# Earlier weights, earlier scores, and a unit between the last tiles of a three-stage transformer kernel

## The diff under test

Three places are changed. The shared weights are loaded once the last mixture tile that reads the overwritten part (tile 11 of 16) has done its up product, and no longer behind all of them. The scores of the last attention chunk are computed at the end of the chunk before, ahead of its `turn_late`. Unit 12's two up products go between the last choice tiles, unit 13's and the down of unit 12 follow; unit 12 then uses PSUM banks 6 and 7. ScalarE's and VectorE's programs keep their order.

```diff
         def up_bank(b):
-            return 4 if isinstance(b, int) and b >= SH_G else 1
+            if b == SH_G:
+                return 6
+            return 4 if isinstance(b, int) and b > SH_G else 1
...
+                low = -(-V.at // (KD * FF))
+                last_low = max(i for i in range(tiles) if i % E0 < low)
...
-                sp.wait_ge(up_ps, tiles)
-                load_shared()
+                    if i == last_low:
+                        sp.wait_ge(up_ps, last_low + 1)
+                        load_shared()
                 store_tile(tiles - 1, (tiles - 1) % 2)
...
             def attend_late(c):
                 last = c == NTW - 1
-                pe.wait_ge(q_ev, 2 * c + 2)
-                pe.wait_ge(k_ev, c + 1)
-                late_scores(c, 0)
                 if not last:
+                    pe.wait_ge(q_ev, 2 * c + 2)
+                    pe.wait_ge(k_ev, c + 1)
+                    late_scores(c, 0)
                     turn_late_x(c + 1)
-                late_scores(c, 1)
+                    late_scores(c, 1)
...
+                if c == NTW - 2:
+                    pe.wait_ge(q_ev, 2 * NTW)
+                    pe.wait_ge(k_ev, NTW)
+                    late_scores(NTW - 1, 0)
+                    pe.wait_ge(l_sub, 2 * c + 2)
+                    late_scores(NTW - 1, 1)
                 pe.wait_ge(l_p, 2 * c + 2)
                 turn_late()
...
                 if LAG <= i < TILES2 + LAG:
                     choice_turn(i - LAG)
+                if i >= TILES2 + 1 and i - TILES2 - 1 < NSH:
+                    pe.wait_ge(a_dc, SH_G)
+                    shared_up(SH_G, i - TILES2 - 1, True)
                 if i > LAG:
                     choice_down(i - LAG - 1, e.pop(i - LAG - 1))
...
+            pe.wait_ge(c_md, TILES2)
+            shared_up(SH_G + 1, 0, True)
             pe.wait_ge(c_yc, TILES2)
+            shared_up(SH_G + 1, 1, True)
+            shared_down(SH_G, SH_G % 2)
             pe.wait_ge(ld_v, 16 * (NLD2 + NLD3))
             pe.wait_ge(eb_set, 16 * NEB)
-            for s in range(SH_G, NU - 1):
-                shared(s, alone=s == SH_G)
+            for s in range(SH_G + 2, NU - 1):
+                shared(s)
```

## The computation

```python
h = attention(x, side, mask, cond_64)            # layernorm, 16 heads of 64, causal, masked, layernorm
x = x + ffn(h)                                   # "mixture": top-1 of 8 experts with capacity, 256 -> 1024 -> 256
# "choices" and "shared units":
y = sum over the top-2 of 8 experts: w * ((leaky(x @ w_gate[e]) * (x @ w_up[e])) @ w_down[e])
y = y + (leaky(x @ sw_gate) * (x @ sw_up)) @ sw_down
# "gated experts", two of 8 per sequence:
x = x + sum_e gates[b, e] * gelu(y @ expert_w[e].T + expert_b[e])
```

## Baseline

| | |
|---|---|
| median of 3 runs | 615.02 us (614.76 to 616.68) |
| profiled execution, its own time | 616.07 us, span 614.3 us |
| PE busy | 541.7 us (88%) |
| VectorE, ScalarE, GpSimd busy | 323.8, 231.8, 245.9 us |
| mean granted TensorE clock | 0.965 |
| the chain that ended last | PE 71%, POOL 8%, DVE 8%, issue 5%, DMA 5% |

### Its profile

One profiled execution on the slowest core, in us unless ns is written; L12 is line 12 of the kernel. 1 busy time (PEld: TensorE's weight loads), 2 busy tenths in 40 slices (PEclk: granted clock), 3 DMA queues, 4 the chain that ended last, 5 costly groups with the idle time before them and its releaser, 6 DMA issues.

```text
span 614.3 us, 11343 instructions
## 1 busy us (share of the span) xinstructions
PE 541.7 (88%) x3716; PEld 460.6 (75%) x3716; DVE 323.8 (53%) x970; ACT 231.8 (38%) x651; POOL 245.9 (40%) x394
## 2 busy tenths in 40 slices
PE   0499999772499999997999999999999999999885
PEld 0488888652489999996887897888888777777664
DVE  3467677749322333671535945444444424666655
ACT  0145445450011111112554335555555534444342
POOL 6312112004211112102834637555555257777860
PEclk9999999895599999999999999999999979999999
DMA  7950000059496552323359004555665423555552
GB/s 169 412 216 2 2 2 1 2 205 411 150 339 225 172 180 53 103 86 93 90 170 327 13 10 120 156 155 158 163 162 152 127 76 106 166 181 177 166 181 71
DMA packets 53204, 88.27 MB, mean 144 GB/s; under 512 B 11250, under 2 KB 43891, under 8 KB 51604
## 3 DMA queue, kind: packets, MB, share of 16 engines
q1 hardware_dynamic: 45028, 65.29, 30.7%
q0 software_dynamic: 8112, 22.16, 14.8%
HBM read 62.38 MB, written 25.04 MB: 142 GB/s over the span
## 4 chain that ended last, share of the span: by engine, by line
PE 71%; POOL 8%; DVE 8%; issue 5%; DMA 5%; ACT 2%; SPq 1%; DVEq 0%; POOLq 0%; ACTq 0%
PE psum L1246 10%; PE psum L1401 9%; PE psum L1482 9%; PE psum L1257 8%; POOL arena L881 7%; PE psum L1127 5%; PE psum L1099 5%; PE psum L1496 5%; PE psum L1411 4%; PE psum L1474 2%; DMA arena<-x,row_tok 2%; POOL iota_i L910 1%; PE psum L1107 1%; PE psum L1429 1%; DMA arena<-x 1%
## 5 line engine op out<-in xcount | busy, mean ns | idle before, releaser
L881 POOL DMA_INDIRECT arena<-x,row_tok x71 | 68.1, 960 | 51.7 <-PE psum L1474 44.6
L881 POOL DMA_INDIRECT arena<-y_sorted,pos_k_i x64 | 64.7, 1011 | 34.8 <-POOL iota_i L910 17.8
L1482 PE MATMUL psum<-big_w,arena 128*128 x284 | 72.9, 379 | 0.0
L1246 PEld LDWEIGHTS psum<-arena,big_w 128*128 128x128 f32 x512 | 62.1, 199 | 2.8 <-issue 1.2
L1246 PE MATMUL psum<-arena,big_w 128*128 128x128 f32 x512 | 62.5, 283 | 1.5 <-DVE arena L2423 1.5
L1762 ACT ACTIVATE arena<-psum,arena 128x128 f32<-128x128 f32 x64 | 18.2, 368 | 118.8 <-PE psum L1246 89.0
L1401 PE MATMUL psum<-arena,big_w 128*128 128x256 f32 x256 | 62.5, 395 | 0.5 <-ACT arena L1845 0.5
L1545 PE MATMUL psum<-big_w,arena 128*128 x256 | 62.9, 379 | 0.0
L1482 PEld LDWEIGHTS psum<-big_w,arena 128*128 128x128 f32 x284 | 53.9, 191 | 7.0
L1257 PE MATMUL psum<-arena 128*128 128x256 f32 (+1 forms) x256 | 57.7, 380 | 0.0
L1401 PEld LDWEIGHTS psum<-arena,big_w 128*128 128x128 f32 x256 | 49.3, 199 | 8.4 <-ACT arena L1845 1.1
(11 more groups left out here) (320 smaller groups left out, 970.5 us busy)
## 6 DMA issues: line engine op xcount, KB each, us to landing
y_sorted<-arena SPq DMA_DIRECT2D x71, 128.0 KB, 2.6
big_w<-w SPq DMA_DIRECT2D x8, 1024.0 KB, 4.9
tokens<-x SPq DMA_DIRECT2D x4, 1024.0 KB, 13.1
x<-tokens SPq DMA_DIRECT2D x16, 256.0 KB, 2.7
z_kept<-arena SPq DMA_DIRECT2D x16, 256.0 KB, 3.1
out<-arena SPq DMA_DIRECT2D x16, 256.0 KB, 2.6
y_late<-arena SPq DMA_DIRECT2D x16, 128.0 KB, 1.7
big_w<-expert_w_t SPq DMA_DIRECT2D x1, 2048.0 KB, 7.5
```

The source lines that it names most:

```text
L881: pool.indirect_dma_start(dst, None, rows, bass.IndirectOffsetOnAxis(ap=idx, axis=0)).then_inc(done, 16)
L1246: mm = pe.matmul(bank[1 + 2 * u + f // 4][:, (f % 4) * P:(f % 4 + 1) * P], big_w[:, c:c + P], g_t[:, k, :], start=k == 0, stop=k == KD - 1)
L1482: mm = pe.matmul(bank[2 + i % RT][:, 0:2 * M1], c_gt[i % RT][:, k, :], mgu_s[:, k, bass.ds(e, 1), :].rearrange("p a m -> p (a m)"), start= ...
```

## On the chip

Faster: a run takes 0.77% less time than it did.

The changed kernel takes 611.16 us (610.17 to 612.49), the kernel before 616.06 us on the same chips (614.76 to 619.22). The ratio is 0.9923, with a 95% interval of 0.9905 to 0.9940: some 4.7 us less (3.7 to 5.9). Where a gain stands beside a ratio it is worked out from the ratio, and the difference of the two medians can be up to 1.2 us away from it. The profiled execution took 610.94 us, with a span of 609.1 us and a mean granted clock of 0.974.

A forecast was written before the change was run, and what follows sets the result against it. The prediction took TensorE to bound the kernel nearly throughout, but not at the three changed places, one feeding a stage that GpSimd paces. It summed 3.1 + 1.6 - 0.6 = 4.1 us, so 610.9 us, range 608.0 to 613.4.

The forecast's parts named there:

- The weights' load: Between mixture and shared units: the last small weight arrives in time, and about 3.1 us come through to the end.
- The last chunk's scores: Attention's end: VectorE's first step about 1.0 us sooner, the waiting output projection 0.6 to 1.0 us sooner; counted at 1.6 us.
- may keep the full clock: Output projection that took 5.38 us: with half the idle time ahead, it may save another 1.6 us.
- The unit between the last tiles: Choices' end: up products ahead of two down products make last store and first gather about 2.2 us later; cost about 0.6 us.
- the repayment: Last stage: GpSimd gets back the 1.15 us lost at 527.24 us to a buffer, and perhaps a little more.
- TensorE's gain at that unit: Up records of 9.98 us move partly into idle time and to full clock; unit 12's down product ends some 4.8 us sooner.
- The strongest way to the other side: Two later stages swallow their gain, gathers and DMA setting their pace; GpSimd's 2.2 us come through whole: about 616 us.

## Review

### Why the prediction was right

The forecast was 610.9 us, in a range of 608.0 to 613.4 us, and the kernel took 611.16 us, 4.7 us less than before. The main cause is that TensorE no longer waits 3.4 us for the shared weights between the mixture and the shared units, which makes that stretch 3.53 us shorter; next to it stands the clock that TensorE keeps in the attention, where a projection takes 3.69 us in place of 5.38. The third part of the change costs time. The sum was close in part by luck: two gains that were too small met a cost that was too small. Also, 4.1 us less were forecast and 4.7 us measured, but the forecast counted from a median of 615.02 us and the kernel before then had 616.06 us, which brought the forecast time to within 0.3 us.

- **The weights' load, forecast at 3.1 us.** Right in kind, and a little small. In the trace the stretch from the mixture's last records to the first shared product shrank from 10.44 to 6.91 us, 3.53 us, with a wait of 0.16 us for VectorE left. With this part alone the kernel took 612.31 us against 614.85 us, and its span was 3.8 us shorter. TensorE works almost without a pause from there to the choices, so the gain passes through: 6.15 us sooner at the first shared product are still 6.02 us at the last up product of the choices.
- **What the forecast left out there.** Behind the old wait the clock is also lowered in some executions. In the kernel with only the scores moved, the granted clock was 0.59 from 284 to 288 us, a mean over its levels of 1.2 and 2.4 GHz, behind an idle time of 3.43 us, and 8 records took 3.58 us in place of 1.99. The kernel with only the unit moved lost the clock there too, behind 3.26 us. In the profiled execution of the kernel before it was 1.00 behind 3.37 us. All five traces in which the wait is gone or filled show 1.00 there. The 12 executions of the changed kernel lie within 2.4 us of each other, and those of the kernel before beside them within 4.5 us (614.76 to 619.22), which fits. But the wait was not traced in each, and it is not the only place: the kernel with only the load moved still spread over 5.3 us, and its trace had a lowered clock behind the choices. The Trainium skill, "TensorE: Matmul & The Clock Gate", Part 1, says that the clock gate's trace events had only these two levels in the three kernels measured, and that the same kernel can show different numbers of slow products from run to run. The traces here agree: behind the same wait, 1.00 from 284 to 288 us in the kernel before, and 0.50 from 285 to 288 us in the one with only the scores moved.
- **The last chunk's scores, forecast at 1.6 us, hedged with "may keep the full clock".** The mechanism was right, and the size small. The output projection of the chunk before the last started 0.27 us sooner, less than the 0.6 to 1.0 us forecast; its wait was now ended by ScalarE's copy of the summed values, and no longer by VectorE. But it took 3.69 us in place of 5.38. Its successor started 1.96 us sooner. With the old order kept and unused products put into the wait, the projection started no sooner (116.37 us) and took 3.69 us too: the clock is the cause, and the order is only the means. Another 0.66 us were won by the end of the mixture, since its first tile took 5.72 us in place of 6.35.
- **The unit between the last tiles, forecast as a cost of 0.6 us.** The sign was right and the mechanism of the cost too: the two up products stand ahead of the last down products and delay them, with them the last store and GpSimd's first gather. The gathers pace the last stage, so that TensorE's gain is worth nothing. In both kernels with the up products there the first gather starts 10.0 us behind the last up product of the choices, and 7.56 or 7.57 us behind it in five kernels without them there (7.89 us in the kernel before, whose clock had fallen there); the delay is 2.45 us, where 2.2 us were forecast. The step that failed is the repayment. The forecast gave back 1.15 us that GpSimd had lost to a buffer at 527 us, and perhaps a little more. But only the profiled execution of the kernel before lost them: from the first to the last gather GpSimd was idle for 21.30 us there and for 20.15 us in each of the seven other traces, with the up products moved or not. So nothing comes back, and from the last up product to the end it takes 127 us with the two up products there, and 124.0 to 126.1 us without.
- **TensorE's gain at that unit, forecast at 4.8 us.** Unit 12's down product came 4.9 us sooner, counted from the last up product of the choices (10.40 us behind it in place of 15.30). That the number fits is luck. The 32 up records ahead of it took 9.98 us in the profiled execution before, at a granted clock of 0.55 from 492 to 498 us, and 7.17 us in three other kernels with the same order; there the down product comes 12.17 us behind. The move itself is worth 1.8 us, and the other 3.1 us are a clock that isn't lowered in each execution. At the end of the kernel TensorE's lead of 1.8 us is worth nothing.
- **What the part costs in time.** With this part alone the kernel is slower, 618.06 us against 614.85 us (2.8 us, 1.5 to 4.2). Without it the rest of the change takes 609.39 us against 614.85 us, 5.6 us less in place of 4.7. With the up products moved behind the last down product, the kernel took 608.90 us against 615.20 us of the kernel before beside it, 5.7 us less. The last two differ from the whole change by 0.9 us each, which lies within the intervals. The traces say about 2 us, and only the part alone shows a cost clear of noise.

The strongest way to the other side that was named, both later stages swallowing their gain, did not come: the shared units and the choices passed 6.0 of 6.15 us on, and only GpSimd's delay of 2.45 us came through nearly whole.

Put together from the traces: 3.5 us of the load, 2.6 us up to the end of the mixture and about 2 us of cost make 4.1 us, against a kernel before that keeps its clock elsewhere. A lowered clock in some of its executions, behind the wait for the weights or behind the choices, can make up the rest towards 4.7 us. That rest was not measured by itself, and it lies within the interval (3.7 to 5.9 us).

### What to carry to other kernels

Before work is put into an engine's idle time, look at what stands behind the idle time on that engine: a product that feeds another engine's queue must not wait behind filler, even where the engine as a whole gets ahead. A load that the next stage waits for can be started as soon as its part of the buffer is free, and removing such a wait gains more than its length if TensorE's clock falls behind it. A wait seen once in one profile (here 1.15 us on a buffer, in an execution whose clock had fallen) is no budget to pay a new delay from, unless another execution shows it too.

### What the runs showed of the hardware

- Useless products made the kernel faster: 26 products in two waits of TensorE (2.94 and 3.29 us of work) took 3.5 us off the time (ratio 0.9943, 2.2 to 4.8 us), with nothing else changed.
- Idle times of the same length are not followed by the same clock. Behind 3.37, 3.43 and 3.26 us for the same load, the profiled executions of three kernels had 8 like records in 1.09, 1.09 and 1.97 us, and the next group of 8 in 1.99, 3.58 and 3.54 us. A shorter wait of 2.99 us ahead of the projection was followed by a lowered clock in all three traces that have it (16 records in 5.38 us), and one of 1.59 us in none of four (3.69 us).
- The clock also fell behind the choices, where TensorE's last waits are only 0.5 to 0.7 us each with little work between: the same 32 records took 9.98, 8.86 and in three traces 7.17 us.
- The first tile of the mixture took 5.52 to 6.01 us in the profiled executions of the five kernels that kept the clock in the projection some 45 us earlier, and 6.35 to 6.61 us in the three that didn't. What links the two stays open.
- GpSimd's gathers mostly followed one another after 1.44 us, 64 in 97 to 99 us, whatever TensorE's lead was: unit 12's down product came from 10.4 to 15.3 us behind the last up product, and the stage's length from first to last gather moved by 1.9 us at most.
